# A graph network of two parts in one launch: the steps of its third SAGE layer in another sequence, its norm tables made in two lots, and its bias tables placed layer by layer

### What does this kernel compute?

```python
h = relu(layernorm(x))
for Wl, bl, Wr in sage:              # 3 layers, relu between them
    mean = segment_sum(h[src], dst) / clip(deg_in, 1)
    h = mean @ Wl + bl + h @ Wr
x = x + h
h = relu(layernorm(x))
for W, b in gcn:                     # 3 layers, relu between them
    m = (h @ W)[src] * rsqrt(deg_out)[src]
    h = segment_sum(m, dst) * rsqrt(deg_in) + b
return x + h
```

### What does the change do?

SAGE3's lists of steps on DVE and on ACT are put in another order, and ACT's copy into the ring works 14 blocks ahead instead of 15. Of the norm tables, the sources' is made after SAGE1, and the targets' after SAGE2, where two reciprocals become products with tables that exist. SyncE copies each SAGE layer's turn of the GCN bias table (12 small transfers) at that layer's end; the roots (9 transfers) follow after SAGE3. In the first layernorm one comparison of 128x512 stands in place of four of 128x128, and its operand is kept as fp16.

```diff
--- before
+++ after
         oh_d = [part[k][:, 0:HALF].bitcast(F16) for k in range(4)]
+        place_pq = sb("place_pq", [P, 2, TILES], F16)
...
-        src_p, dst_p = [wa[:, k * TILES:(k + 1) * TILES] for k in range(4, 6)]
+        src_p, dst_p = place_pq[:, 1, :], place_pq[:, 0, :]
...
-            def store_roots():
-
-                sp.wait_ge(s_root_parts, 1)
-                for r in range(9):
-                    sp.dma_start(roots_of[:, r, :].rearrange("(n c) p -> c n p", c=ROOTS), root_t[r % 3][:, :, :]).then_inc(s_roots, 16)
+            def place_bias(ph):
+
+                l = LAYERS.index(ph)
                 sp.wait_ge(s_cut, 1)
-                for l in range(3):
-                    for i in range(RPP):
-                        for r in range(3):
-                            at = slice(9 * i + 3 * r, 9 * i + 3 * r + 3)
-                            sp.dma_start(b_gcn[l][at, i * D:(i + 1) * D], b_cuts[l][32 * r:32 * r + 3, :]).then_inc(s_roots, 16)
+                for i in range(RPP):
+                    for r in range(3):
+                        at = slice(9 * i + 3 * r, 9 * i + 3 * r + 3)
+                        sp.dma_start(b_gcn[l][at, i * D:(i + 1) * D], b_cuts[l][32 * r:32 * r + 3, :]).then_inc(s_roots, 16)
+                if ph == SAGE3:
+                    sp.wait_ge(s_root_parts, 1)
+                    for r in range(9):
...
                 layer_stored(ph)
-                if ph == SAGE3:
-                    store_roots()
...
                 for_ring(sp, stages)
+                if ph in SAGES:
+                    place_bias(ph)
...
                 if ph == SAGE3:
-                    stages = [(15, rows_out_t), (16, stage_idx), (7, l_prod_out), (0, l_finish), (4, l_deviation)]
+                    stages = [(4, l_deviation), (14, rows_out_t), (15, stage_idx), (7, l_prod_out), (0, l_finish)]
...
                     if ph == SAGE3:
-                        act.wait_ge(s_tables, 3)
+                        act.wait_ge(s_tables, 4)
                     layer(ph)
...
                         dve.wait_ge(s_oh_used[after % 4], t * PAIR + (after // 4 + 1))
-                        for h, places in ((0, dst_p), (1, src_p)):
-                            for n in range(PAIR):
-                                last_op = dve.tensor_scalar(oh_pq[k][:, h, n, :], iota16[:, 0:P], places[:, bass.ds(b * PAIR + n, 1)],
-                                                            None, ALU.is_equal)
-                        last_op.then_inc(s_pq[k], 1)
+                        dve.tensor_tensor(oh_pq[k][:, :, :, :], place_pq[:, :, bass.ds(b * PAIR, PAIR)].unsqueeze(3)
+                                          .to_broadcast([P, 2, PAIR, P]), iota16[:, 0:P].unsqueeze(1).unsqueeze(1)
+                                          .to_broadcast([P, 2, PAIR, P]), ALU.is_equal).then_inc(s_pq[k], 1)
...
-            def norms():
-
+            def refine(y, deg, value):
+
+                step(dve.tensor_tensor(factor, y[:, :], y[:, :], ALU.mult))
+                step(dve.tensor_tensor(factor, factor, deg, ALU.mult))
+                step(dve.tensor_scalar(factor, factor, -0.5, 1.5, ALU.mult, ALU.add))
+                dve.tensor_tensor(y[:, :], y[:, :], factor, ALU.mult).then_inc(s_tables, 1)
+                dve.wait_ge(s_tables, value)
+
+            def source_norms():
                 dve.wait_ge(s_sqrt, 2)
-                for y, deg in ((norm_dst, deg_in), (norm_src, deg_out[:, :])):
-                    step(dve.reciprocal(y[:, :], y[:, :]))
-                    step(dve.tensor_tensor(factor, y[:, :], y[:, :], ALU.mult))
-                    step(dve.tensor_tensor(factor, factor, deg, ALU.mult))
-                    step(dve.tensor_scalar(factor, factor, -0.5, 1.5, ALU.mult, ALU.add))
-                    dve.tensor_tensor(y[:, :], y[:, :], factor, ALU.mult).then_inc(s_tables, 1)
-                    dve.wait_ge(s_tables, 2 if y is norm_dst else 3)
-                step(dve.tensor_tensor(norm_both[:, :], norm_dst[:, :], norm_src[:, :], ALU.mult))
-                dve.reciprocal(root, norm_dst[:, :]).then_inc(s_root, 1)
+                step(dve.reciprocal(norm_src[:, :], norm_src[:, :]))
+                refine(norm_src, deg_out[:, :], 2)
+
+            def target_norms():
+
+                step(dve.tensor_tensor(norm_dst[:, :], norm_dst[:, :], inv_deg[:, :], ALU.mult))
+                refine(norm_dst, deg_in, 3)
+                dve.tensor_tensor(root, norm_dst[:, :], deg_in, ALU.mult).then_inc(s_root, 1)
+                dve.tensor_tensor(norm_both[:, :], norm_dst[:, :], norm_src[:, :], ALU.mult).then_inc(s_tables, 1)
...
                 if ph == SAGE3:
-                    stages = [(0, l_invert), (1, l_differ), (7, load_starts), (6, fold_margin), (3, l_combine), (0, l_scale), (1, l_square),
-                              (2, l_residual), (0, l_shift), (1, l_add(0)), (7, add_first), (1, l_add(1)), (9, onehots), (7, add_second),
-                              (2, l_statistics)]
+                    stages = [(7, load_starts), (6, fold_margin), (7, add_first), (1, l_differ), (9, onehots), (1, l_square), (7, add_second),
+                              (1, l_add(0)), (3, l_combine), (1, l_add(1)), (2, l_residual), (0, l_invert), (2, l_statistics), (0, l_scale),
+                              (0, l_shift)]
...
                     if ph == SAGE1:
-                        norms()
+                        source_norms()
+                    if ph == SAGE2:
+                        target_norms()
...
                     layer(ph)
-                    if ph == SAGE1:
+                    if ph == SAGE2:
                         turn_roots()
```

More of the change, by code:

```diff
@@ L478, in store_rows @@
                     store_out(b, is_last(b), result[k], s["stored"][k])
-            def store_roots():
-                sp.wait_ge(s_root_parts, 1)
-                for r in range(9):
-                    sp.dma_start(roots_of[:, r, :].rearrange("(n c) p -> c n p", c=ROOTS), root_t[r % 3][:, :, :]).then_inc(s_roots, 16)
+            def place_bias(ph):
+                l = LAYERS.index(ph)
                 sp.wait_ge(s_cut, 1)
-                for l in range(3):
-                    for i in range(RPP):
-                        for r in range(3):
-                            at = slice(9 * i + 3 * r, 9 * i + 3 * r + 3)
-                            sp.dma_start(b_gcn[l][at, i * D:(i + 1) * D], b_cuts[l][32 * r:32 * r + 3, :]).then_inc(s_roots, 16)
+                for i in range(RPP):
[5 more added lines that the diff above has]
+                    for r in range(9):
+                        sp.dma_start(roots_of[:, r, :].rearrange("(n c) p -> c n p", c=ROOTS), root_t[r % 3][:, :, :]).then_inc(s_roots, 16)
             def load_bias(ph, t, k, b):
@@ L784, in general_layer @@
                 if ph == SAGE3:
-                    stages = [(9, rows_out_t), (7, g_prod_out), (0, g_finish), (4, g_deviation)]
+                    stages = [(4, g_deviation), (9, rows_out_t), (7, g_prod_out), (0, g_finish)]
                 elif ph in SAGES:
```

### Where does the old version spend its time?

The page is one execution under the profiler, slowest core; times in us unless marked ns, Lnnn a source line. Parts: engine busy times, 40 slices in busy tenths (PEclk is TensorE's granted clock), DMA queues, the critical chain, the costliest instruction groups (busy, mean ns, idle before and its releaser), DMA issues.

```text
span 4865.7 us, 131352 instructions
## 1 busy us (share of the span) xinstructions
PE 3937.0 (81%) x25907; PEld 3169.7 (65%) x25907; DVE 3923.6 (81%) x11005; ACT 3366.1 (69%) x9803; POOL 2503.5 (51%) x2380
## 2 busy tenths in 40 slices
PE   0056668999979999957777888879998999988888
PEld 0011117999979999946565666667776777766666
DVE  6999997888888888847767777767886787878888
ACT  0056668999968998846666666667776777766666
POOL 2000005666646666534333434357776777777775
PEclk9965558999989999989999999989999999999999
DMA  2056666666646666556767677678887888789998
GB/s 62 0 166 221 213 218 187 201 199 202 202 140 202 200 199 202 184 160 213 215 213 218 210 219 218 210 229 247 250 252 218 249 253 249 238 283 314 311 313 281
DMA packets 594774, 1041.48 MB, mean 214 GB/s; under 512 B 127956, under 2 KB 129684, under 8 KB 594699
## 3 DMA queue, kind: packets, MB, share of 16 engines
q1 hardware_dynamic: 518283, 883.84, 55.5%
q0 software_dynamic: 76416, 156.83, 13.3%
HBM read 628.11 MB, written 412.67 MB: 214 GB/s over the span
## 4 chain that ended last, share of the span: by engine, by line
DVE 24%; issue 22%; PE 20%; ACT 14%; DMA 7%; DVEq 5%; POOL 3%; ACTq 2%; SPq 1%; POOLq 0%
PE bank L1540 8%; DVE ring L1294 5%; ACT part L675 5%; DMA slot_rows<-h_b,idx_four 4%; PE bank L1547 4%; DVE bn L1166 3%; POOL slot_rows L625 3%; DMA slot_rows<-h_a,idx_four 3%; DVE onehot L1254 2%; PE bank L1572 2%; ACT result L694 2%; DVE xt_sb L1032 2%; ACT ring L736 2%; ACT result L699 2%; ACT xt_sb L735 2%
## 5 line engine op out<-in xcount | busy, mean ns | idle before, releaser
L625 POOL DMA_INDIRECT slot_rows<-h_a,idx_four x1176 | 1234.3, 1050 | 1727.6 <-issue 1128.6
L625 POOL DMA_INDIRECT slot_rows<-h_b,idx_four x1176 | 1244.4, 1058 | 585.2 <-issue 513.0
L1294 DVE TENSOR_TENSOR ring<-ring,bank 128x368 f32 x2352 | 1251.6, 532 | 157.1 <-DVE ring L1294 78.4
L1254 DVE TENSOR_SCALAR onehot<-cst,slot_place 128x368 fp32r<-128x368 f32 x2352 | 890.5, 420 | 7.3 <-issue 4.2
L1572 PE MATMUL bank<-cst,x_rows 128*128 128x128 f32 x4704 | 720.5, 277 | 90.2 <-DMA x_rows<-h_a 48.7
L675 ACT ACTIVATE part<-bank,inv_deg 128x128 f32<-128x128 f32 x2352 | 675.4, 375 | 137.9 <-PE bank L1547 133.3
L1554 PE MATMUL bank<-onehot,slot_hi 128*128 128x368 f32 x1960 | 739.9, 377 | 20.3 <-issue 7.1
L736 ACT COPY ring<-bank 128x512 f32<-128x512 f32 x1176 | 713.6, 607 | 21.7 <-PE bank L1572 21.7
L1540 PEld LDWEIGHTS bank<-w_l,ring 128*128 128x128 f32 x4704 | 627.5, 198 | 108.6 <-issue 73.0
L1540 PE MATMUL bank<-w_g,ring 128*128 128x128 f32 x4704 | 684.0, 289 | 0.0
L1540 PE MATMUL bank<-w_l,ring 128*128 128x128 f32 x4704 | 649.0, 283 | 32.5 <-issue 21.7
(11 more groups left out here) (172 smaller groups left out, 4647.4 us busy)
## 6 DMA issues: line engine op xcount, KB each, us to landing
h_a<-result SPq DMA_DIRECT2D x588, 256.0 KB
x_rows<-h_a SPq DMA_DIRECT2D x588, 256.0 KB
h_b<-result SPq DMA_DIRECT2D x588, 256.0 KB
x_rows<-h_b SPq DMA_DIRECT2D x588, 256.0 KB
res_rows<-x SPq DMA_DIRECT2D x198, 256.0 KB
res_rows<-residual SPq DMA_DIRECT2D x196, 256.0 KB
out<-result SPq DMA_DIRECT2D x195, 256.0 KB
keys<-x SPq DMA_DIRECT2D x192, 256.0 KB, 3.5
```

Of the source, the lines that this page charges most:

```text
L625: pool.indirect_dma_start(slot_rows[k][:, j, :], None, H_IN[ph][:, :], bass.IndirectOffsetOnAxis(ap=idx_four[r // UN][:, k * PAIR + j:k * ...
L1254: last_op = dve.tensor_scalar(onehot[k][:, j, :], place_iota, slot_place[:, bass.ds(b * PAIR + j, 1)], None, ALU.is_equal)
L1294: return dve.tensor_tensor(at, at, slot_banks(ph, k)[j][:, 0:WIN].rearrange("d (i p) -> d i p", i=RPP), ALU.add)
```

### What were the times without the change?

| | us |
|---|---|
| median of 3 runs (4863.67 to 4879.93) | 4877.14 |
| the profiled execution's own time | 4867.57 |
| span of its profile | 4865.7 |

### What was expected?

SAGE3, the main term, was taken to become bound by PE at about 885 us. The sum was 4877 - 180 (SAGE3) - 24 (between layers) - 20 (normalisation) = 4653 us; predicted 4650 us, range 4575 to 4750.

### Faster or slower?

Run time went down by 2.5%.

The changed kernel takes 4753.34 us (median of 4 runs, 4742.96 to 4761.41) against 4874.96 us before (now also of 4): a ratio of 0.9752, with a 95% interval of 0.9725 to 0.978. It is faster by 122 us, about half of what was forecast, and ends 3 us above the forecast range.

A forecast was written before the change was run, and what follows sets the result against it.

The forecast's parts named there:

- The step that failed: SAGE3: with the new order each engine finds its operands ready, PE runs near its busy time, about 885 us; minus 180 us.
- the 224 of my sum: Whole kernel: the forecast savings of 180 us in SAGE3, 24 between layers and 20 in the normalisation, taken from 4877 us.
- between the layers: Passages between layers: moved copies and root stores, reciprocals made products, targets' tables off the way into SAGE2; together minus 24 us.
- 13 us, as forecast: Way into SAGE2: two reciprocals of 5.05 us become products and the targets' tables leave that way; minus 13 us.
- 26 were forecast: Ahead of SAGE3's first loads: SyncE's root stores and bias copies move away, about 26 us less.
- 15 were forecast: Ahead of GCN1: root stores after SAGE3 and 12 copies at the layer's end add 15 us.
- the layernorm: Normalisation, DVE busy 461.17 of 470 us: four compares of 0.73 us become one put at 0.6; minus 20 us in all.
- The strongest way to slower: SAGE3: late combine delays PE's dense product, statistics wait for the residual add; 0.4 us more per block, 4931 us; slower 0.03.

### Why was the prediction right in direction and wrong in size?

**The step that failed: SAGE3 was to lose 180 us, and lost 82.** With SAGE3's old sequence put back alone the kernel takes 4835.55 us, with the new one 4753.34. I took PE as what would bound the stage once DVE's waits for ACT were gone: 852 us busy, and 885 us at a busy share of 0.96 as in SAGE1. And I took all of DVE's idle time for such waits. It was not. At the top of each turn of eight blocks DVE's sequencer loads 16 ring positions into registers, and in SAGE3 that takes 5.2 us (median) before the change and 6.1 us after it, while DVE stands still. Loads are not counted as busy time and are in no group of instructions, so DVE's true need in the new order is not 779 us but those and the 139 us of the 23 loads, 918 us, more than PE's 885. The stage took 979; without the loads, too, it took 55 us more than DVE's busy time. Nor were the 885 us a floor: PE was busy 852 us in the old order but 794 in the new one, and with the loads taken out the whole stage took 834.

**The main cause, shown.** With the loads taken out of SAGE3's loop (the registers loaded ahead of it then serve every turn, so later blocks' messages are added at the first blocks' places, by the same operations), the changed kernel takes 4594.26 us, 159 us less, and the stage 834 us in place of 979. The kernel before, treated likewise, takes 4805.15 us, 70 us less. So without the loads the whole change is worth 4805.15 - 4594.26 = 211 us; with them it is worth 122. The new sequence does what I argued: without the loads PE waits 2.1 us for the ring adds in 750 us, where it waited 137.9 in 900 with them. But it removes the slack in which the old one hid about half of the loads (122 us of them, for 63 us of the stage). Where DVE waited anyway, a load cost half of its time; in the new order the loads' 139 us cost 145 us of the stage. Cutting each load into four smaller ones, one at every second block, brought next to nothing back: 1.46 us each, 5.8 us a turn, the stage at 980 us and 4742.02 us in all.

That the 211 us come close to the 224 of my sum is partly luck. Without the loads SAGE3 falls from 1001 us to 834, where I had 1064 to 885: both ends of my step were 50 to 60 us too high.

**How the profile of before misled, and how it could have told.** 177.0 us of idle time stood ahead of the combining add, which I put down to ACT, the releaser the row names for 106.4 us of it. That row also held 54.3 us under "issue", and waits of up to 5.5 us, about as long as a load. With the loads out of the old order the wait fell to 102.7 us (in 900 us, where the 177.0 were in 950) and its longest from 5.5 us to 2.8. So ACT was a true cause of much of it, but not of all. A wait is put down to the semaphore that came last, also when what held the operation back was its own queue. The chain of the kernel before showed the loads in SAGE3 too, under "issue": from 2150 to 3100 us it has 20 pieces of 3.5 to 5.3 us, nearly one per turn, each ending with a load. One of them (start, duration), and the row of the load that ran meanwhile (ns, then its start in us):

```profile
2577.45 5.26 issue
...
L1268 DVEq TENSOR_LOAD <-ring_at x1: 6160/6160/6160, 2576.5 to 2576.5; - x1
```

The page of the kernel before named DVE's queue as well, with DVEq at 5% of its chain; after the change it is 8%, and the load has a line of its own there:

```profile
DVE 26%; PE 21%; issue 20%; ACT 11%; DVEq 8%; DMA 7%; POOL 3%; ACTq 2%; SPq 1%; POOLq 0%
PE bank L1551 8%; DVE ring L1301 5%; DVEq L1275 4%; DVE bn L1173 4%; DMA slot_rows<-h_b,idx_four 4%; ACT part L677 3%; PE bank L1558 3%; POOL slot_rows L627 3%; DMA slot_rows<-h_a,idx_four 3%; PE bank L1567 3%; DVE onehot L1261 3%; ACT result L701 2%; DVE xt_sb L1037 2%; ACT ring L738 2%; PE bank L1583 2%
```

4% of 4741.2 us is some 190 us for one kind of instruction that no list of busy times has.

**Near enough: between the layers, 24 us.** Everything in the change but the sequence is worth 39 us by the run with the old sequence; read off the two traces it is 33, of which the first layernorm is 8 and the passages are 25. From SAGE1's first load to PE's first product of SAGE2 it is now 1403.22 - 736.84 = 666.4 us, where it was 1423.85 - 744.6 = 679.2: 13 us, as forecast. From there to SAGE3's first load it is 657.7 us in place of 688.0: 30 us, where 26 were forecast for the 36 bias copies and 9 root stores that SyncE no longer issues there (12 copies now stand in their place). From the end of the last store's issue to GCN1's first load it is 19.9 us in place of 1.9: 18 us lost, where 15 were forecast. By the transfers' own times before the change (8.44 us for the roots, 25.04 for 36 copies, so some 8.4 for 12) the 26 and the 15 would have been 25 and 17: that the 25 us of the passages meet my 24 owes something to errors that cancel.

**Mis-sized: the layernorm, 8 us in place of 20.** One comparison of 128x512 with a broadcast operand takes 0.68 us, not the 0.6 I put it at; four of 128x128 took 0.73. I gave 20 us for it, though 0.13 us x 196 blocks would be 25; the 0.05 us that it saved make 10.

**The strongest way to slower did not come.** I feared that the combining add, now behind both ring adds, would hold everything back, and that the statistics would wait for the residual add just ahead of them. From 2100 to 3000 us after the change, the idle time ahead of the combining add is 0.0 us, and ahead of the statistics 4.8.

**The range was too narrow.** The sum was 4653 us and the range 4575 to 4750; of the 100 us between the sum and 4753.34 the SAGE3 term accounts for 98. My upper end of 4750 left no room for losing half of one term on which the whole sum hung.

### What carries over to other kernels?

Before a reordering is priced, add to each engine's busy time what its sequencer does while the engine stands still: register loads above all, which are in the chain of waits (DVEq and its like) and in the instruction's own rows, but in no list of busy times. Removing waits is worth only what is left down to the next engine's true need, and a serial cost that was half hidden inside those waits shows its full price afterwards. A long wait put down to an engine that had finished earlier is a sign that the waiting engine's own queue was what held it; long pieces of "issue" in the chain, once per turn of a loop, are another.

### What did the runs show of the hardware?

A register load's time differs greatly between stages. The same load of 16 registers took 1.10 us in SAGE1 (0.07 us a register), 1.1 to 1.6 in GCN1, and 4.5 to 7.5 in SAGE3 (0.28 to 0.47 a register); one of 4 took 0.34 us at its fastest and, where SAGE3's loop loaded 4 at a time, 1.46 at the median. The Trainium skill, in "Runtime: NRT & Kernel Launch", section "Instruction fetch mechanics", puts a TENSOR_LOAD, which on that page reads from HBM, at about 200 ns per register; by that page 16 registers would be 3.2 us, an estimate. The loads here read a table in SBUF, and their times lie on both sides of it.

What slows it in SAGE3 stays open. The rate of transfers alone it is not: in the stretch of GCN1 to GCN3 they ran at 264 GB/s, more than SAGE3's 234, with loads of at most 1.8 us there. Within SAGE3 it begins early: of the loads of 4 registers, the first, ahead of the stage's first one-hot products, took 0.35 us, and the next three 0.96 to 0.98. No run here told apart what in the stage does it.
